# A conv-attention and mixture-of-experts block: gates and projections turned earlier, one pair of the second chunk left whole in fp32

## What was changed

Six things are changed together. The projections read a packed copy: ScalarE copies every fourth column of `go` into `gop` (the memory of `sqj`) right after the gelu, and the projections come behind the transposes of chunk 0 and not ahead of them. The transpose of the gates goes into bank 4, which needs one low half less, and stands between the first and the second block of (1,0); ScalarE takes the gates ahead of the gelu of (1,0). The transposes of chunk 5, which use bank 4 too, wait until the gates are copied. The gate rows of chunk 0 come in two transfers of two experts each, into memory of their own (`gb0`, in `xT`, which is not used any more), and those of chunk 1 follow without a wait. Pair (1,0) is whole. Pair (0,5) gets its high half from ScalarE like all others, which takes the cast off VectorE. `SECOND_CHUNK` puts the four kept products one pair or more later, and the low half of chunk 5 moves behind the split of (1,4).

```
-WHOLE = {0: (0, 1, 2, 3, 4), 1: (), NCH - 1: (4, 5)}
+WHOLE = {0: (0, 1, 2, 3, 4), 1: (0,), NCH - 1: (4, 5)}
-HIGH_BY_SCALAR = (0, 1, 2, 3, 4, 5)
-SECOND_CHUNK = {1: ((0, 0), (0, 1)), 2: ((0, 2), (0, 3)), 3: ((1, 0),), 4: ((1, 1),)}
+SECOND_CHUNK = {1: ((0, 0),), 2: ((0, 1), (0, 2)), 3: ((0, 3), (1, 0)), 4: ((1, 1),)}
+LAST_LOW_AT = 4
...
+        gb0 = xT[0:C, 0:E * CH]
+        gop = sqj
...
+            for i in range(2):
+                sp.dma_start(gb0[:, 2 * i * CH:2 * (i + 1) * CH].rearrange("p (e n) -> p e n", n=CH),
+                             gates[2 * i:2 * i + 2, 0:CH].partition_broadcast(C)).then_inc(gb0_in[i], 16)
-            for c in range(NCH + 1):
+            for c in range(1, NCH + 1):
                 if c < NCH:
                     for e in range(E):
-                        if c:
+                        if c > 1:
                             sp.wait_ge(y_gated, (c - 1) * E + e + 1)
...
+            act.wait_ge(gelu_o, len(GO_PARTS))
+            act.activation(gop[:, :], go[0:C, :].rearrange("p (n f) -> p n f", f=4)[:, :, 0],
+                           ACT.Copy).then_inc(go_packed, 1)
...
-                act.activation(gateT[:, :], bank(5, NT * E, 128), ACT.Copy).then_inc(gT_copied, 1)
+                act.activation(gateT[:, :], bank(4, NT * E, 128), ACT.Copy).then_inc(gT_copied, 1)
...
+                    if is_chunk(c, 1) and p == TURN_GATES_AT:
+                        take_gates()
                     gelu(c, p)
...
-                if not high_by_scalar(c, p):
-                    dve.tensor_copy(hi, h).then_inc(hi_copied, 1)
-                    dve.wait_ge(hi_copied, hi_count(c, p))
...
-                    if is_chunk(c, 1) and p == TURN_GATES_AT + 2:
-                        low_from_bank(5)
                     if not is_whole(c, p):
                         split(c, p)
+                    if is_chunk(c, 1) and p == LAST_LOW_AT:
+                        low_from_bank(5)
...
-                          go[0:C, b * 4 * HP:(b + 1) * 4 * HP].rearrange("p (n f) -> p n f", f=4)[:, :, 0],
+                pe.matmul(bank(1 + 2 * b, cols=HP), pars[0:C, P_PROJ:P_PROJ + C], gop[:, b * HP:(b + 1) * HP],
...
+            turn_back(1, 0)
+            pe.wait_ge(go_packed, 1)
             projection(0)
             projection(1)
-            turn_back(1, 0)
...
-                pe.wait_ge(ln[1]["lo"], 5)
-                pe.transpose(bank(5, NT * E, 128), gate[:, :], ident).then_inc(gT_done, 1)
+                pe.wait_ge(ln[1]["lo"], 4)
+                pe.transpose(bank(4, NT * E, 128), gate[:, :], ident).then_inc(gT_done, 1)
```

More of the change, by code:

```diff
@@ L124, in is_whole @@
     return isinstance(c, int) and p in WHOLE.get(c, ())
-def high_by_scalar(c, p):
-    return not is_chunk(c, 0) and p in HIGH_BY_SCALAR
 def pairs_until(c, p):
     return (divmod(n, NPAIR) for n in range(c * NPAIR + p + 1))
[L137 to L142, removed]
 def splits(c, p):
@@ L286, in build @@
         att_ready, attT_done, attT_copied = sem("att_ready"), sem("attT_done"), sem("attT_copied")
+        go_packed = sem("go_packed")
         av_done, gelu_o, proj_done, proj_ready = sem("av_done"), sem("gelu_o"), sem("proj_done"), sem("proj_ready")
@@ L291, in build @@
         l1_done, gelu_done, h_split, l2_done = sem("l1_done"), sem("gelu_done"), sem("h_split"), sem("l2_done")
-        hi_copied = sem("hi_copied")
         gates_out, gb_in = sem("gates_out"), [sem(f"gb_in{e}") for e in range(E)]
+        gb0_in = [sem(f"gb0_in{i}") for i in range(2)]
         y_gated, acc_done = sem("y_gated"), sem("acc_done")
@@ L556, in gelu @@
                     act.wait_ge(h_split, splits(c, p - 2))
-                if high_by_scalar(c, p):
-                    act.wait_ge(l2_done, 2 * (c * NPAIR + p - HB + 1))
-                    act.activation(cols(h_hi, p % HB, 2 * CH).rearrange("p (j n) -> p j n", n=CH), src, ACT.Gelu)
+                act.wait_ge(l2_done, 2 * (c * NPAIR + p - HB + 1))
+                act.activation(cols(h_hi, p % HB, 2 * CH).rearrange("p (j n) -> p j n", n=CH), src, ACT.Gelu)
                 act.activation(cols(hf, p % 2, 2 * CH).rearrange("p (j n) -> p j n", n=CH), src,
@@ L590, in chunk @@
                     if is_chunk(c, 1):
-                        if p == TURN_GATES_AT:
-                            take_gates()
                         if p == TURN_GATES_AT + 1:
@@ L860, in output @@
             def output(c, e):
-                dve.wait_ge(gb_in[e], 16 * c + 16)
+                if is_chunk(c, 0):
+                    dve.wait_ge(gb0_in[e // 2], 16)
+                else:
+                    dve.wait_ge(gb_in[e], 16 * c)
                 if not is_chunk(c, 0):
@@ L866, in output @@
                     dve.wait_ge(y0_done, c * E + e + 1)
-                    dve.tensor_tensor(cols(yg, e), cols(y0, c * E + e), cols(gb, e), ALU.mult).then_inc(y_gated, 1)
+                    dve.tensor_tensor(cols(yg, e), cols(y0, c * E + e), cols(gb0, e), ALU.mult).then_inc(y_gated, 1)
                 else:
@@ L896, in _ @@
             output(NCH - 1, E - 2)
-            dve.wait_ge(gb_in[E - 1], 16 * NCH)
+            dve.wait_ge(gb_in[E - 1], 16 * (NCH - 1))
             dve.wait_ge(acc_done, (NCH - 1) * E)
@@ L928, in turn_back @@
                         pe.wait_ge(ln[1]["lo"], c - 1)
+                    if c == NCH - 1:
+                        pe.wait_ge(gT_copied, 1)
                 which = "by_scalar" if c in BY_SCALAR else "by_vector"
@@ L1034, in projection @@
             def projection(b):
-                pe.matmul(bank(1 + 2 * b, cols=HP), pars[0:C, P_PROJ:P_PROJ + C],
-                          go[0:C, b * 4 * HP:(b + 1) * 4 * HP].rearrange("p (n f) -> p n f", f=4)[:, :, 0],
+                pe.matmul(bank(1 + 2 * b, cols=HP), pars[0:C, P_PROJ:P_PROJ + C], gop[:, b * HP:(b + 1) * HP],
                           start=True, stop=True).then_inc(proj_done, 1)
+            turn_back(1, 0)
+            pe.wait_ge(go_packed, 1)
             projection(0)
             projection(1)
-            turn_back(1, 0)
             def turn_gates():
                 pe.wait_ge(gate_done, 1)
-                pe.wait_ge(ln[1]["lo"], 5)
-                pe.transpose(bank(5, NT * E, 128), gate[:, :], ident).then_inc(gT_done, 1)
+                pe.wait_ge(ln[1]["lo"], 4)
+                pe.transpose(bank(4, NT * E, 128), gate[:, :], ident).then_inc(gT_done, 1)
             pe.wait_ge(lastrow_set, 2)
@@ L1071, in first_product @@
                 for j in (2 * p, 2 * p + 1):
+                    if is_chunk(c, 1) and j == 2 * TURN_GATES_AT + 1:
+                        turn_gates()
                     w = slice(j * 128, (j + 1) * 128)
@@ L1122, in chunk @@
                             turn_back(1, d)
-                    if is_chunk(c, 1) and p == TURN_GATES_AT:
-                        turn_gates()
                     if is_chunk(c, 1) and p == TURN_GATES_AT + 1:
```

2 lines of the change are left out of this document (1 added, 1 removed).

## The computation

```
t = tokens(x + conv_attention(layernorm_c(x)))
xn = layernorm(t)
scores = xn @ gate_w + gate_b                      # 4 per token
masked = top2(softmax(scores)), divided by its sum
h = gelu(xn @ w1[e] + b1[e])                       # 96 -> 384, exact gelu
y[e] = h @ w2[e] + b2[e]                           # 384 -> 96
out = t + sum over e of masked[:, e] * y[e]
```

## Where the time went without the edit

| | us |
|---|---|
| median of 3 runs | 141.62 (141.44 to 141.75) |
| the profiled execution | 141.43 |
| its span in the profile | 139.6 |
| TensorE busy | 131.2 (94%) |
| VectorE busy | 107.4 (77%) |
| ScalarE busy | 81.4 (58%) |
| GpSimd busy | 53.1 (38%) |

### One profiled run, no edit

One profiled execution on the slowest core, in us unless ns is written; L12 is line 12 of the kernel. 1 busy time (PEld: TensorE's weight loads), 2 busy tenths in 40 slices (PEclk: granted clock), 3 DMA queues, 4 the chain that ended last, 5 costly groups with the idle time before them and its releaser, 6 DMA issues.

```text
span 139.6 us, 2296 instructions
## 1 busy us (share of the span) xinstructions
PE 131.2 (94%) x727; PEld 110.2 (79%) x727; DVE 107.4 (77%) x289; ACT 81.4 (58%) x139; POOL 53.1 (38%) x55
## 2 busy tenths in 40 slices
PE   6989999999998998999999599999999999999990
PEld 2445555999996966877798499999999999999980
DVE  5798957899777477998965985788697887788723
ACT  2896965322324606687686445786776676686420
POOL 8599596400000000420914594415232222424241
PEclk9999999999999999999999869999999999999999
DMA  4799500000000000000015132122022112111201
GB/s 120 260 207 272 117 0 5 0 2 0 0 5 0 0 0 2 0 0 0 5 41 177 65 125 67 42 85 59 30 82 70 62 41 86 42 42 62 65 2 42
DMA packets 6606, 7.97 MB, mean 57 GB/s; under 512 B 2331, under 2 KB 6147, under 8 KB 6501
## 3 DMA queue, kind: packets, MB, share of 16 engines
q1 hardware_dynamic: 6195, 7.42, 18.6%
q10 hardware_dynamic: 402, 0.44, 1.0%
HBM read 6.94 MB, written 0.92 MB: 56 GB/s over the span
## 4 chain that ended last, share of the span: by engine, by line
PE 73%; ACT 8%; DMA 6%; DVE 5%; issue 4%; POOL 1%; POOLq 1%; ACTq 0%; SPq 0%; DVEq 0%
PE psum L940 14%; PE psum L941 13%; PE psum L942 13%; PE psum L965 9%; PE psum L1101 4%; PE psum L975 3%; PE psum L973 3%; PE psum L978 3%; PE psum L1032 3%; DMA gb<-gates 2%; DMA pars<-par 2%; PE psum L935 2%; ACT diag_hi L463 2%; DMA gates<-gateT 2%; ACT xn_lo L459 2%
## 5 line engine op out<-in xcount | busy, mean ns | idle before, releaser
L647 DVE TENSOR_TENSOR h_lo<-hf,h_hi 128x768 fp32r<-128x768 f32 x29 | 38.1, 1317 | 11.5 <-ACT hf L560 11.5
L447 POOL TENSOR_TENSOR xs<-xs,yg 96x384 f32<-96x384 f32 x23 | 25.6, 1114 | 40.6 <-DVE yg L870 33.8
L559 ACT ACTIVATE h_hi<-psum 128x768 fp32r<-128x768 f32 x28 | 22.7, 812 | 20.0 <-PE psum L942 16.6
L940 PE MATMUL psum<-xn_hi,w_hi 97*128 (+1 forms) x70 | 25.6, 366 | 0.0
L941 PE MATMUL psum<-xn_hi,w_lo 97*128 (+1 forms) x70 | 24.0, 342 | 0.0
L942 PE MATMUL psum<-xn_lo,w_hi 97*128 (+1 forms) x70 | 24.0, 342 | 0.0
L560 ACT ACTIVATE hf<-psum 128x768 f32<-128x768 f32 x29 | 23.3, 804 | 0.5 <-PE psum L942 0.5
L940 PE MATMUL psum<-h_hi,w_hi 128*96 128x384 f32 x58 | 20.0, 344 | 1.8 <-DVE h_lo L647 1.8
L440 POOL TENSOR_TENSOR xs<-xs,pr 96x384 f32<-96x384 f32 x6 | 6.4, 1099 | 37.7 <-DVE gs L693 31.6
L941 PE MATMUL psum<-h_hi,w_lo 128*96 128x384 f32 x58 | 19.8, 342 | 0.0
L942 PE MATMUL psum<-h_lo,w_hi 128*96 128x384 f32 x58 | 19.7, 340 | 0.0
(11 more groups left out here) (166 smaller groups left out, 216.3 us busy)
## 6 DMA issues: line engine op xcount, KB each, us to landing
gb<-gates SPq DMA_DIRECT2D x24, 144.0 KB, 2.7
xs<-x SPq DMA_DIRECT2D x1, 864.0 KB, 9.8
out<-xs SPq DMA_DIRECT2D x5, 144.0 KB, 2.0
w1s<-w SPq DMA_DIRECT2D x1, 576.0 KB
w2s<-w SPq DMA_DIRECT2D x1, 576.0 KB, 6.6
xT<-xt SPq DMA_DIRECT2D x1, 432.0 KB, 4.5
xT<-xt SPq DMA_DIRECT2D x1, 288.0 KB, 3.7
pars<-par ACTq DMA_DIRECT2D x1, 196.5 KB
```

Of the source, the lines that this page charges most:

```text
L447: pool.tensor_tensor(cols(xs, c), cols(xs, c), cols(yg, e), ALU.add).then_inc(acc_done, 1)
L559: act.activation(cols(h_hi, p % HB, 2 * CH).rearrange("p (j n) -> p j n", n=CH), src, ACT.Gelu)
L647: dve.tensor_tensor(lo, h, hi.bitcast(F32), ALU.subtract).then_inc(h_split, 1)
L940: pe.matmul(o, w_hi, m_hi, start=start, stop=False)
```

## Forecast, written ahead of the run

TensorE is busy from the first matmul of pair (2,0) to the end, so its start sets the time. Early 1.5 plus late 0.9 us gave 2.4 us off 141.62: 139.2 us, range 138.0 to 140.9.

## Measured

Faster: a run takes 1.6% less time than it did.

The changed kernel takes 139.28 us (median of 4, 138.92 to 139.68) against 141.69 us for the kernel before on the same chip (median of 4, 141.44 to 144.55): ratio 0.9839, 95% interval 0.9815 to 0.9864. The forecast was 139.2 us in a range of 138.0 to 140.9. Faster it is, and the size is right; two terms inside the sum were wrong and cancelled, as the experiments show.

The account below looks back on a forecast made before the run.

Parts of the forecast that it names:

- Early part, 1.5 us: Projections and opening products of chunk 0: packed reads and transposes put first shift the work 1.5 us earlier, bounds 1.2 to 1.7.
- The rival that the projection is not quicker: Projections: packing saves nothing, so the early shift is only 0.45 us and the time 140.3 us; chance 0.03.
- Gates: Gates' transpose between the halves of (1,0): gateT done 1.53 us earlier, at 67.77, first load issued at 70.0, in old-profile time.
- Landing, 3.4 us: First 288 KB load of chunk 0's gate rows: lands 3.4 us after issue, with 3.3 and 6.6 as ends.
- From 3.4 us on each us is one us.: Splits from (1,2) on, behind the double load on VectorE: each us of landing beyond 3.4 costs one us.
- Turns: "the one that waits goes first": VectorE's two-SBUF-input ops and GpSimd's 1.02 us adds after the landing alternate; a waiting add goes ahead of a split.
- The rival that VectorE wins the turns: Product (0,3) follows split (1,3) ahead of the add; TensorE hardly waits, 3.3 us gained in all, 138.3 us; chance 0.15.
- The two waits, 1.1 and 0.6 to 0.8 us: TensorE ahead of (2,0): waits 1.1 us for product (1,0), then 0.6 to 0.8 us at the loop's entry.
- The loop's wake, 0.2 us: TensorE at the loop's entry: starts 0.2 us after the last low half; 2.21 us if the loop must be fetched.
- the rival of no change: Loop's entry costs a transfer's 2.2 us in place of 0.2, plus a little clock: 141.6 us; chance 0.05.
- The clock falls again: Rival: TensorE's new waits ahead of (2,0) lower the granted clock, costing 0.9 to 1.6 us: 140.1 to 140.8; chance 0.30.
- The late double load: Rival: chunk 0's gate load lands late; gain gone at 5.8 us, 142.4 us at a landing of 6.6; chance 0.07.

Follow-up runs that it names:

- second run: The changed kernel measured again with no edit, also the source of the second trace: mean 139.11 us, ratio 0.9817.
- one edit alone: Changed kernel with the projections reading every fourth value again, still behind the transposes: mean 140.08 us, 0.97 more than the changed kernel.
- the other: Changed kernel with the packed projections put ahead of the transposes of chunk 0 again: mean 139.55 us, 0.44 more.
- first trace: Trace of the changed kernel's first run, no further edit: profiled execution 139.68 us, median of the run 139.28 us.

## Looking back

### Why the forecast held, step by step

*The bound.* Right: (2,0) sets the end. With the low half early the trace gains 1.2 us at (2,0), and the executions 1.0; with the load behind four others it loses 1.1, and its execution 1.07 against the second run's.

*Early part, 1.5 us.* Right in size and cause. The second product of the opening came at 52.18 where it stood at 53.67 before, 1.49; one edit alone gives 0.97, the other 0.44. The rival that the projection is not quicker is out, by 0.97 us against 2.03 for the same columns. ScalarE's packing pass took 1.25 us and not 0.8, but it ends some 1.6 us ahead of the transposes and costs nothing. The Trainium skill, page SBUF — State Buffer, section "Door 1: The DMA port swizzle", calls a stride of four fp32 free; for this read the trace does not agree, and the measurement decides.

*Gates.* Right up to the load. The forecast had gateT done at 66.3 and the load issued at 68.5; the second trace has the write issued at 66.42 and the load at 68.73. What the earlier gates are worth in time stays open: 1.3 to 1.7 us at (2,0) in the one trace with the gates at their old place, but 0.2 us in the two executions of that kernel at the full clock (139.31). So no run shows which of the late edits the 0.9 us of the late part come from.

*Pair (1,0) and the cast, worth nothing on VectorE.* Right for the pair (no difference when it is split again). The cast was not tried apart.

*Landing, 3.4 us.* Too short: 3.8 in the second trace, 4.2 in the first. The figure was worked out from the second of the old loads of 144 KB, and a load of 288 KB took longer.

*"From 3.4 us on each us is one us."* Wrong. The table has it: a product (0,0) that starts 0.9 us earlier than in the second trace changed nothing, one that starts 2.4 us later cost 1.1 us. VectorE's length after the landing is not fixed.

*Turns: "the one that waits goes first".* Wrong as it was used, and this is the step that hid the landing's error. (A turn is the time in which one of the two engines runs and the other is held.) The row at 79.24 was read as an add let in ahead of any split. But the split that follows a product directly starts within 0.3 us of the add which that product releases, and went ahead of it at (1,2) in every trace where it had no gap to wait out; at (1,3) it went either way. With a gap (four loads, both times) the add was first. One add's turn fewer lies ahead of the low half than the forecast had, three and not four. What decides at equal starts the rows don't say. From the landing to the end of the low half the forecast had 82.1 - 73.4 = 8.7 us, the two traces 7.96 and 7.88. So the landing was 0.4 to 0.8 too short and the turns 0.7 to 0.8 too long. That the two errors have one size is luck: nothing in the working ties them together.

*The rival that VectorE wins the turns.* It was half of the truth: VectorE won at both splits and the adds held the products behind them, and the time was still the forecast's, since the landing came later.

*The two waits, 1.1 and 0.6 to 0.8 us.* Right in place. Measured 1.14 and 0.98 in the first trace, 0.65 and 1.02 in the second.

*The loop's wake, 0.2 us.* Nearer 0.36: the low half ends at 81.27, the matmul starts at 81.64. The other end, 2.2 us, is out, and the rival of no change with it.

*The clock falls again.* Not in the forecast's case, but real: it fell in two of ten executions of the changed kernel, which took 2.1 us more; it was priced at 0.9 to 1.6, with a chance of 0.30. The price let part of the slow stretch fall into the second wait. In the trace of the one load, whose waits are 1.18 and 0.56 us, little of it does: (2,0) starts at 81.75, and 11 of its matmuls stand 0.32 us apart, until 85.28. The stage:

```profile
80.00:85.30 5.30, 4.74 (x18) 4.10 (x19) 3.06 (x4) 1.61 (x3) 4.78 (x4) 0.68 0.21 61
```

*The late double load.* Out: even 576 KB landed in 4.3 us, so 6.6 from w2s was too far an end. 5.8 us was not the point where the gain is gone either: with the product 2.4 us later than in the second trace, as a landing of 6.2 us would put it, the mean is 140.54.

What the forecast didn't weigh at all is whether the moved steps were needed: the low half of chunk 5 and the products were taken as they came. The low half was better ahead of the load, by 1.0 us of time (1.2 in the traces), and with it there the products were better at their old places, by 0.8 us in the traces; the mean times, 0.24 us apart, don't settle that.

### What to carry to other kernels

When a late transfer is brought forward, look again at every step that was moved to make room for it: a step that fits into the idle time ahead of the transfer costs nothing there, and behind it stands in line with all the rest. Where two engines hold each other up, count how many turns the other gets ahead of the step that is waited for: in the traces here, grouping operations so that it gets one fewer gained 0.8 us, and starting 0.7 to 0.9 us earlier gained nothing. And a total that comes out right does not vouch for its terms: compare each start and each length with the forecast's.

### What the runs showed of the hardware

- A transfer of gate rows spread over 96 partitions, the first of its group, took 2.6 and 3.0 us for 144 KB, 3.8 to 4.2 us for 288 KB and 4.3 us for 576 KB from issue to landing: from 144 to 576 KB, four times the bytes cost 1.3 to 1.7 us.
- GpSimd's add took 1.59 us in place of 1.01 beside a split that took its plain 0.95, and a split took 1.77 beside an add that took its plain 1.01. On such pairs the Trainium skill, page SBUF — State Buffer, section "SBUF: two separate sides", says that whichever starts first keeps the ports for its whole instruction; the traces agree on the whole instruction, but by their recorded starts the split that went ahead was sometimes the later one by 0.3 us.
- The granted clock fell after waits of 1.18 and 0.56 us with 1.05 us of matmuls between (one load) and after 0.91 and 0.94 (pair (1,0) split again, below), and not after 0.65 and 1.02 (changed kernel, second run) or 1.14 and 0.98 (first run). So the lengths of these two waits don't tell by themselves whether it falls. Of the same kernel some executions fall and others not, two of ten for the changed kernel. In the kernels with the low half early, where at most one wait of 1.1 us is left, it fell behind that wait in none of the three traces, and no execution of 18 had a mean clock under 0.996.

```profile
78.94 0.40 PE L937 MATMUL psum<-h_hi,w_hi 128*96 128x384 f32 x1 [0.91 <-DVE yg L865]
...
81.15 0.68 PE L937 MATMUL psum<-xn_hi,w_hi 97*128 x1 [0.94 <-DVE xn_lo L629]
81.63 0.52 PE L938 MATMUL psum<-xn_hi,w_lo 97*128 x1
```

In that trace 19 matmuls from 81.63 on follow each other at 0.32 us, in place of 0.174.
